# Fetching and turning the first adjacency pieces during the projection stage of a graph-attention kernel, with all loops written out

### What is the reference?

```python
# N = 8192 rows, D = 512, F = 64, HID = 1024; adj is 8192 x 8192 int32
h = layernorm(x, ln1_g, ln1_b)
Wh = h @ W
f_src, f_dst = Wh @ a[:F, 0], Wh @ a[F:, 0]
e = f_src[:, None] + f_dst[None, :]
e = where(e >= 0, e, 0.2 * e)
att = softmax(where(adj > 0, e, -9e15), axis=1)
x = x + (att @ Wh) @ fc_w.T + fc_b
h2 = layernorm(x, ln2_g, ln2_b)
m = gelu(h2 @ fc1_w.T + fc1_b)
out = x + m @ fc2_w.T + fc2_b
```

### What was edited?

The hardware loops are written out on all engines. In the x stage, x is turned on TensorE as it lands, not normalised: the mean is taken out through the weights (a second sum of `wx` is subtracted from them), and the projected rows are multiplied by the inverse deviation. Six pieces of the adjacency of block 0 are fetched into the place of `uv` during the x stage, converted by halves between the copies of the turned x, and five of them are transposed there; signs of its first four slots are made there too, after the first 512 scores have gone through DRAM. Pieces 6 and 7 go to the ring when x has left it. The high and low parts of the MLP weights are made one a slot from slot 4 of block 0 to slot 4 of block 1, groups 2 and 3 of `uv` in slots 1 and 5, and in block 0 ScalarE makes two of four signs, not one. Some buffers no longer share memory, and increments of semaphores that nobody waited for are gone.

```diff
+    EARLY = 6
+    EARLY_AFTER = {3: 0, 5: 1, 8: 2, 10: 3, 13: 4, 15: 5}
+    EARLY_BYTES = {5: 0, 7: 1, 9: 2, 11: 3, 14: 4}
+    EARLY_TURN = {6: 0, 8: 1, 10: 2, 12: 3, 15: 4}
+    EARLY_SIGNS = {10: 0, 12: 1, 13: 2, 15: 3}
     BYTES = 2
     CR = 4
 
-    def w_chunks(j):
-
-        return range(j, j + 1) if j < 12 else range(2 * j - 12, min(2 * j - 10, 16))
+    def w_chunk(n, j):
+
+        return {(0, j): j - 4 for j in range(4, 16)}.get((n, j), {(1, j): 11 + j for j in range(1, 5)}.get((n, j)))
...
+        return range(1 if n and b in (3, 4, 5) else 2, 4)
...
+        adj_early = uv[:].rearrange("p t c -> p (t c)").bitcast(I32)[:, 0:2048 * EARLY]\
+            .rearrange("p (s w) -> p s w", s=EARLY)
...
-            with sp.Fori(1, 4) as i:
-                for u in range(4):
-                    used = in_register(sp, 16 * i + (4 * u - 12))
-                    sp.wait_ge(x_turned, used)
-                    load_xin(4 * i + u, u)
-
-
-            sp.wait_ge(wh_ready, NBL)
-            for q in range(4):
-                sp.dma_start(s_dram[0:1, QC * q:QC * q + QC].rearrange("a (b p k) -> (a p) b k", p=Q, k=4),
-                             s_tab[Q * q:Q * q + Q, :].rearrange("p (b k) -> p b k", k=4)).then_inc(s_stored, 16)
-            sp.wait_ge(s_stored, 64)
-            sp.dma_start(snat, s_dram.rearrange("a (t p) -> (a t) p", p=P)).then_inc(s_landed, 16)
-
-            def load_srows(n):
-
-                sp.dma_start(srows[:, n % 2, :], s_dram[0:1, bass.ds(n * 512, 512)].to_broadcast([P, 512]))\
-                  .then_inc(srow_landed, 16)
-
-            load_srows(0)
...
+            load_early(0)
+            for b in range(4, NBL):
+                sp.wait_ge(x_turned, 4 * b - 12)
+                load_xin(b, b % 4)
+                if b in EARLY_AFTER:
+                    load_early(EARLY_AFTER[b])
+                if b == 9:
+
+                    sp.wait_ge(wh_ready, 4)
+                    sp.dma_start(*s_rows_of(0, 0, 4)).then_inc(first_s_stored, 16)
+                    sp.wait_ge(first_s_stored, 16)
+                    load_srows(0)
+            for i in range(EARLY, EARLY + RING):
+                sp.wait_ge(x_turned, 4 * (12 + i % RING) + 4)
+                load_piece(0, i)
...
+            def early_bytes(i, half):
+
+                if not half:
+                    act.wait_ge(early_landed[i], 64)
+                    if i >= BYTES:
+                        act.wait_ge(turned, i + 1 - BYTES)
+                cols = slice(1024 * half, 1024 * half + 1024)
+                done = act.activation(byte_ring[:, i % BYTES, cols].bitcast(I8), adj_early[:, i, cols], ACT.Sign,
+                                      scale=-1.0, bias=0.5)
+                if half:
+                    done.then_inc(bytes_ready, 1)
+
+            def early_sign(b, k):
+
+                if b == 0 and k == 2:
+                    act.wait_ge(srow_landed, 16)
+                if k == 2:
+                    act.wait_ge(wh_ready, b + 1)
+                done = act.activation(sbi[:, b, :, k], srows[:, 0, :], ACT.Sign, bias=d_tab[:, 4 * b + k:4 * b + k + 1])
+                if k == 3:
+                    done.then_inc(act_signs, 1)
+
+            def piece(b, u):
+
                 for k in range(4):
+                    if b == 0 and k == 3:
+                        act.wait_ge(prep_sums, 1)
                     move_xT(b, k)
-                if more:
+                    if b in EARLY_BYTES and k in (0, 2):
+                        early_bytes(EARLY_BYTES[b], k // 2)
+                    if b in EARLY_SIGNS and k in (1, 3):
+                        early_sign(EARLY_SIGNS[b], 2 + k // 2)
...
-            with act.Fori(1, 3) as i:
-                for u in range(4):
-                    piece(4 * i + u, u)
-            for u in range(4):
-                piece(12 + u, u, more=False)
-                if u < RING:
-                    load_piece(0, u)
...
             parts(0)
+            to_bytes(0, 6)
             parts(1)
-            to_bytes(0, 0)
-            to_bytes(0, 1)
-            parts(2)
-            load_next(0, 0)
-            load_next(0, 1)
-            to_bytes(0, 2)
-            to_bytes(0, 3)
-            take_signs(0, 0)
-            load_next(0, 2)
-            load_next(0, 3)
-            take_signs(0, 1)
-            act.wait_ge(table_step, 8)
-            act.activation(ab_tab[:], ab_tab[:], ACT.Exp).then_inc(exps_done, 1)
-            take_signs(0, 2)
-
-            act.activation(rstd[:, 0, :], mhalf[:], ACT.Gelu)
-            to_bytes(0, 4)
-            to_bytes(0, 5)
-            parts(3)
-            load_next(0, 4)
...
+            def piece(b, u, landed):
+
+                pe.wait_ge(xin_landed[u], landed)
                 for k in range(4):
-                    if k < 2:
-                        pe.wait_ge(xhat_done, 2 * b + (k + 1))
-                    else:
-                        pe.wait_ge(xhat_act, 2 * b + (k - 1))
-                    for c in range(KC):
-                        at = 512 * k + P * c
-                        mm = pe.transpose(turn[:, k % 2, P * c:P * c + P], xin[u][:, at:at + P], ident[:])
-                    mm.then_inc(x_turned, 1)
+                    if k == 3:
+                        pe.wait_ge(stats_step, b + 1)
+                    turn_x(b, u, k)
                     if k:
                         project_x(b, u, k - 1)
-                    elif before:
+                    else:
                         project_x(b - 1, u - 1, 3)
-
-                if before:
-                    pe.wait_ge(wh_ready, b)
-
-            piece(0, 0, False)
+                    if k == 0:
+                        pe.wait_ge(wh_ready, b - 1)
...
-            with pe.Fori(2, NB) as n:
+            for n in range(2, NB):
...
-            def normalise(b, u):
+            dve.wait_ge(prep_sums, 2)
+            prep.wait()
+            prep.did(dve.scalar_tensor_tensor(wx, rowp[:, 1, 0:66].unsqueeze(1).to_broadcast([P, KC, F + 2]), -1.0 / D, wx,
+                                              ALU.mult, ALU.add))
+
+            def keep_wh(b, u):
+
                 dve.wait_ge(rstd_ready, b + 1)
-                for k in range(2):
-                    xt = xin[u][:, D * k:D * k + D]
-                    dve.tensor_scalar(xt, xt, mv[:, u % 2, k, 0:1], rstd[:, u % 2, k:k + 1], ALU.subtract, ALU.mult)\
-                       .then_inc(xhat_done, 1)
-
-            def keep_wh(b, u):
-
                 dve.wait_ge(wh_done, b + 1)
                 got = rowp[:, u % 2, 0:264].rearrange("p (k f) -> p k f", k=4)
-                dve.tensor_tensor(whs[:, bass.ds(4 * b, 4), :], got[:, :, 0:F],
+                dve.tensor_tensor(wh_scaled[:, u % 2], got, rstd[:, u % 2, :].unsqueeze(2).to_broadcast([P, 4, F + 2]), ALU.mult)\
+                   .then_inc(wh_step, 1)
+                dve.wait_ge(wh_step, b + 1)
+                dve.tensor_tensor(whs[:, bass.ds(4 * b, 4), :], wh_scaled[:, u % 2, :, 0:F],
                                   crow[:, 0:F].unsqueeze(1).to_broadcast([P, 4, F]), ALU.add)
-                dve.tensor_scalar(s_tab[:, bass.ds(4 * b, 4)], got[:, :, F], crow[:, F:F + 1], None, ALU.add)
-                dve.tensor_scalar(d_tab[:, bass.ds(4 * b, 4)], got[:, :, F + 1], crow[:, F + 1:F + 2], None,
-                                  ALU.add).then_inc(wh_ready, 1)
+                dve.tensor_tensor(sd_tab[:, :, bass.ds(4 * b, 4)].rearrange("p v t -> p t v"), wh_scaled[:, u % 2, :, F:F + 2],
+                                  crow[:, F:F + 2].unsqueeze(1).to_broadcast([P, 4, 2]), ALU.add).then_inc(wh_ready, 1)
...
+            for b in range(NBL):
+                if b + 2 < NBL:
+                    stats(b + 2, (b + 2) // 4, (b + 2) % 4)
+                if b in EARLY_TURN:
+                    turn_piece(0, EARLY_TURN[b])
+                if b in EARLY_SIGNS:
+                    own_signs(0, EARLY_SIGNS[b])
+                keep_wh(b, b % 4)
+                if b == 3:
+                    dve.wait_ge(wh_ready, 4)
+                    tab.did(dve.tensor_scalar(nd_tab[:, 0:16], d_tab[:, 0:16], -1.0, None, ALU.mult))
+                    tab.wait()
+            dve.wait_ge(wh_ready, NBL)
...
+            masks(0, 0)
             dve.wait_ge(exps_done, 1)
 
-            uv_rows(0)
-            uv_rows(1)
-            dve.wait_ge(wsum_done, 1)
-            turn_piece(0, 0)
-            turn_piece(0, 1)
-            uv_rows(2)
-            turn_piece(0, 2)
-            turn_piece(0, 3)
-            own_signs(0, 0)
-            masks(0, 0)
-            row_tables()
-            own_signs(0, 1)
+            uv_rows(0, 0)
             masks(0, 1)
-            own_signs(0, 2)
-            uv_rows(3)
+            uv_rows(0, 1)
+            turn_piece(0, 5)
+            uv_rows(0, 2)
+            uv_rows(1, 0)
+            masks(0, 2)
+            uv_rows(1, 1)
+            masks(0, 3)
+            uv_rows(1, 2)
             for j in range(16):
                 slot(0, j, halves=0)
```

(139 more changed lines are left out.)

225 lines of the change are left out of this document (93 added, 132 removed).

### What does the profiler show before the change?

The page is one execution under the profiler, slowest core; times in us unless marked ns, Lnnn a source line. Parts: engine busy times, 40 slices in busy tenths (PEclk is TensorE's granted clock), DMA queues, the critical chain, the costliest instruction groups (busy, mean ns, idle before and its releaser), DMA issues.

```text
span 1752.9 us, 40014 instructions
## 1 busy us (share of the span) xinstructions
PE 1627.2 (93%) x14105; PEld 1494.4 (85%) x14105; DVE 1282.6 (73%) x2429; ACT 1200.5 (68%) x1524; POOL 78.3 (4%) x202
## 2 busy tenths in 40 slices
PE   4882768999999999999999999999999999999998
PEld 4872657998999989899989899898999998989977
DVE  5757778877777777778777777777777877777553
ACT  3656668777777777777777677777777777777322
POOL 2210000000000000000000000000000000000000
PEclk9995889999999999999999999999999999999999
DMA  7738999897988888797979788787879787988110
GB/s 171 174 88 188 248 232 264 195 212 192 221 201 203 207 198 204 198 216 183 211 192 217 191 221 200 201 212 197 200 204 212 185 212 189 219 205 201 34 37 24
DMA packets 176793, 331.22 MB, mean 189 GB/s; under 512 B 22400, under 2 KB 22592, under 8 KB 174528
## 3 DMA queue, kind: packets, MB, share of 16 engines
q1 hardware_dynamic: 101312, 185.65, 42.4%
q10 hardware_dynamic: 75264, 142.64, 34.5%
HBM read 311.41 MB, written 16.81 MB: 187 GB/s over the span
## 4 chain that ended last, share of the span: by engine, by line
PE 84%; DMA 7%; ACT 3%; issue 3%; DVE 2%; ACTq 1%; SPq 0%; DVEq 0%
PE acc L712 18%; PE acc L714 18%; PE turn L756 7%; PE turn L758 7%; PE turn L757 7%; PE rowp L767 7%; PE rowp L768 7%; PE rowp L769 6%; DMA adj_ring<-in_adj 5%; PE rowp L659 2%; PE turn L745 1%; PE turn L673 1%; PE turn L735 1%; ACT byte_ring L524 1%; PE turn L736 1%
## 5 line engine op out<-in xcount | busy, mean ns | idle before, releaser
L712 PE MATMUL acc<-uv,edges 128*128 128x195 bf16 x4096 | 741.0, 250 | 56.5 <-DVE edges L1013 47.8
L714 PE MATMUL acc<-uv,signs 128*128 128x195 bf16 x4096 | 739.0, 251 | 0.0
L524 ACT ACTIVATE byte_ring<-adj_ring 128x2048 int8<-128x2048 int32 x256 | 486.2, 1900 | 77.2 <-DMA adj_ring<-in_adj 38.3
L712 PEld LDWEIGHTS acc<-uv,edges 128*128 128x128 fp8e4 x4096 | 407.4, 99 | 117.9 <-issue 116.8
L535 ACT ACTIVATE signs<-srows,d_tab 128x512 int8 (+1 forms) x541 | 428.3, 868 | 37.1 <-issue 32.6
L714 PEld LDWEIGHTS acc<-uv,signs 128*128 128x128 fp8e4 x4096 | 405.3, 99 | 1.0
L584 ACT ACTIVATE m_f<-turn,c 128x256 f32<-128x256 f32 x256 | 121.1, 473 | 346.3 <-PE turn L758 346.2
L756 PE MATMUL turn<-h2h,w1h 128*128 128x256 f32 x1024 | 303.6, 296 | 16.2 <-issue 13.4
L758 PE MATMUL turn<-h2h,w1l 128*128 128x256 f32 x1024 | 289.2, 282 | 0.0
L757 PE MATMUL turn<-h2l,w1h 128*128 128x256 f32 x1024 | 287.5, 281 | 0.0
L997 DVE TENSOR_SCALAR signs<-srows,nd_tab 128x512 uint8 (+1 forms) x483 | 221.8, 512 | 36.4 <-PE acc L714 36.3
(11 more groups left out here) (124 smaller groups left out, 1416.7 us busy)
## 6 DMA issues: line engine op xcount, KB each, us to landing
adj_ring<-in_adj ACTq DMA_DIRECT2D x512, 256.0 KB, 4.9
adj_ring<-in_adj SPq DMA_DIRECT2D x512, 256.0 KB, 4.1
xnext<-in_x SPq DMA_DIRECT2D x32, 512.0 KB, 5.2
out_rows<-xrows SPq DMA_DIRECT2D x32, 512.0 KB, 6.1
adj_ring<-in_x ACTq DMA_DIRECT2D x16, 256.0 KB, 5.4
adj_ring<-in_x SPq DMA_DIRECT2D x16, 256.0 KB, 5.2
srows<-f_src_rows SPq DMA_DIRECT2D x16, 256.0 KB, 5.8
xrows<-in_fc_wT SPq DMA_DIRECT2D x16, 256.0 KB, 8.7
```

The source lines that it names most:

```text
L524: act.activation(byte_ring[:, at, :].bitcast(I8), adj_ring[:, slot, :], ACT.Sign, scale=-1.0, bias=0.5)\
L712: pe.matmul(acc[:, s, 0:PART], eb[:, (b // 4) % 2, b % 4, P * s:P * s + P, k], uv[:, c, 0:PART], start=(c == 0), stop=(c == NT - 1), skip_ ...
L714: mm = pe.matmul(acc[:, s, PART:2 * PART], sbm[:, b % CR, P * s:P * s + P, k], uv[:, c, PART:2 * PART], start=False, stop=(c == NT - 1), s ...
```

### How fast was the old version?

| what | value |
|---|---|
| median of three runs | 1764.29 us |
| the profiled execution's own time | 1754.84 us |
| its span in the trace | 1752.9 us |
| TensorE matmuls busy | 1627.2 us (93%) |
| VectorE busy | 1282.6 us (73%) |
| ScalarE busy | 1200.5 us (68%) |
| moved by DMA | 331.22 MB, 189 GB/s in the mean |
| mean granted TensorE clock | 0.981 of full speed |

### Did it help?

The edit saved 2.7% of the run time.

The kernel takes 1715.2 us after the change (median of four runs, 1711.63 to 1720.76), and 1763.64 us before it (median of four, 1758.52 to 1765.44). The ratio is 0.9734 with a 95% interval of 0.9708 to 0.9759. The profiled execution of after took 1711.63 us, with a span of 1709.9 us; the span before was 1752.9 us, so the two traces differ by 43.0 us.

What follows compares the result with a forecast made beforehand. The prediction took TensorE to bound the kernel from about 300 us on, so the change could only bring that moment forward and remove idle time behind it. 10 + 32 - 5 + 13 = 50 of 1764.3 gave 1714 us, between 1695 and 1739.

Steps and rivals of the forecast that it cites:

- x stage ends earlier: Projection of x: without normalising, transfers and TensorE become about equal; end near 112 us, not 122.1, 10 us earlier.
- from its end to piece 8 of block 0: Between x stage and block 0: pieces 0 to 7 already on chip, about 35 us left before piece 8, 32 less.
- given back from there to the first MLP product: Block 0: its slots carry a second ScalarE sign and two groups of weights, giving back 5 us.
- loops written out: Loop turns: unrolling takes away TensorE's idle of 1 us at each of 13 turns, 13.4 us in all.
- The rival that the longer program would leave engines waiting for instructions: All 14 blocks: some 5 us of instruction waiting each, costing 70 us, ending near 1785; chance of slower 0.05.
- What bounds the kernel: From about 300 us on: TensorE is the bound, and the remaining some 1450 us is the same work in order.

### Why the prediction came out as it did

The time was forecast at 1714 us and measured at 1715.2, but this is a sum in which one step failed and another is explained only in part by its reason. That it came so close is partly luck. The forecast gain was 50 us; the medians differ by 48.4 us and the two traces by 43.0, since the traced executions lie below their medians by different amounts. By the two traces, the 43.0 us are made up as follows. The main cause of the gain is the second line, the shorter way from the end of the x stage into block 0, 32.2 us: 17.1 us of it go with the six adjacency pieces fetched early and 13.3 with the later place of the weight groups. The loops follow with 12.4 us.

| step | forecast us | measured us |
|---|---|---|
| x stage ends earlier | 10 | 0.3 |
| from its end to piece 8 of block 0 | 32 | 32.2 |
| given back from there to the first MLP product | -5 | -1.9 |
| loops written out | 13 | 12.4 |

**The x stage failed as a step.** It was to end 10 us earlier, since x is no longer normalised by VectorE and ScalarE and transfers and TensorE would come out about equal. The first half is so: with x turned as it lands and no early pieces, the stretch from the request for x piece 6 to the end of the stage took 71.0 us, not 80.5 (70.3 and 70.5 in two kernels with the same x stage). Before, ScalarE normalised part of x between its copies of the turned x, and TensorE waited for it in that stretch 12 times, 7.9 us in all; without the normalising it waited 0.8 us. The loops of the x stage were written out in the same edit, and the two were not tried apart. But with the early pieces the stretch took 76.8 us. Of the 5.8 us more, 4.0 go with one wait of SyncE, for the stored scores: SyncE sent 512 scores to DRAM behind queued pieces of x and adjacency and did nothing for 10.2 us (6.0 to 6.4 us in the three kernels without early pieces), so half of an x piece was asked for 6.3 us late; VectorE waited 6.79 us for that piece and TensorE 3.02 us for VectorE. With that one wait moved two pieces back, the stretch took 72.8 us and the kernel 1708.35 us. The other 1.8 us stay open: the transfers, conversions and transposes of the early pieces share the stage, and were not tried apart. The last 3.3 us were lost at the start of the run: piece 6 was asked for at 45.76 us and not at 42.42, in an execution whose first matmuls ran at about half rate until 39 us, not 30 (last section). So 9.5 - 5.8 - 3.3 leaves 0.4, measured 0.3. The Trainium skill, page "DMA: Bandwidth & Descriptors", section "Rules for kernel authors", says, of overlapping a transfer with compute, to issue the DMA early and to wait on its semaphore late; the trace agrees, with 4.0 us of the x stage for one wait moved.

**The step to piece 8 has the right size for half of its reason.** The forecast laid all 32 us on eight pieces being on chip already, with only two groups of attention weights left ahead of piece 8. With all of block 0 sent through the ring again, the weight groups, the early signs and the written-out loops kept as changed, and the first masks on VectorE behind two groups of weights, piece 8 was still 15.1 us nearer to the x stage than before (46.8 us behind it, not 61.9), and the kernel took 1719.43 us. Of these 15.1, 13.3 are the place of the weight groups: with the groups put back, one ahead of the first conversion and the others ahead of the requests for pieces 2, 3 and 6, piece 8 came 60.1 us behind the x stage and the kernel took 1734.74 us. There the first conversion started 7.3 us later, and ScalarE's requests for the next pieces, which stood behind one more group in its program, 14.6 us later; the transfers moved 34 GB/s from 120 to 140 us, and with the later groups 194 GB/s. The early pieces bring the other 17.1 us, and give 5.8 back in the x stage. Early pieces without the later groups were not run, so the split holds for this order of taking things back. That the scores no longer go through DRAM ahead of the first pieces was worth nothing with the groups put back: putting that trip back too gave 1735.63 us beside 1734.74, as ScalarE came to the first conversion only 14.9 us behind the x stage. With the later groups it comes there at 7.6 us, and what the trip would cost then is not shown. The forecast also read its row one piece off, the conversion at 189.57 us being that of piece 9; piece 8 was at 184.79. Counted to piece 9, the gain behind the x stage is 33.8 us, so this moved the sum little.

**The term given back was too large.** Block 0's fuller slots were to cost 5 us. From the conversion of piece 8 to the first MLP product the trace has 109.4 us before and 111.4 after, some 1.9 more; counted from piece 9, whose row the forecast used, it is 3.5 more. In both traces the transfers are at their fullest there, with a DMA share of 1.05 and 1.06 from 200 to 220 us.

**The loops** were forecast at 13.4 us from TensorE's idle time at 13 loop turns. The stretch behind the first MLP product is 12.4 us shorter, and the loops over the middle blocks written out alone, in the kernel before, took 14.7 us off (1747.24 us beside 1761.96), and its trace is 14.7 us shorter behind that product. So the rest of the change costs some 2 us there, for which no run gives the cause. The rival that the longer program would leave engines waiting for instructions did not come about: TensorE is busy for 100.00 of 100 us from 400 to 500 us, where it was busy for 98.93.

**What bounds the kernel** was read rightly. Behind the first MLP product TensorE sets the time: all five traced kernels that share the changed code of that part, with their first MLP product between 257.4 and 288.4 us, take 1446.1 to 1447.4 us from there, so what was gained ahead of it reached the end in full.

### What carries over to other kernels?

When the first pieces of a stage come late, look at what stands ahead of the first conversion, and between a conversion and the request for the next piece, on the engine that issues both, before spending memory on fetching earlier. Here the later place of the weight groups alone brought piece 8 13 us nearer, and six pieces fetched ahead 17 us, less 6 that they cost the stage they were hidden in. In measured time the groups were worth 15 us (1734.74 and 1719.43 us); the early pieces 4 to 7 us (two intervals that overlap), and 11 us with SyncE's wait moved (1719.43 and 1708.35 us). A queue that also feeds a busy stage should not wait for the landing of its own small store; put other requests between the store and the wait. A loop turn of 1 us on the engine that bounds the kernel costs its full time at each turn, and a view of that engine's waits shows it as one row.

### What did the runs show that was not expected?

The first matmuls run at about half rate, for a length that differs between executions of the same code. Timeline of TensorE, rows of the projection of x, first in the changed kernel with the early pieces taken back:

```profile
28.38 1.81 PE L718 MATMUL rowp<-m_f,xT 128*128 128x66 f32 x8
...
30.79 1.00 PE L718 MATMUL rowp<-m_f,xT 128*128 128x66 f32 x8
```

and in the one in which the weight groups are put back in their old place besides, whose x stage is the same program:

```profile
43.57 1.81 PE L718 MATMUL rowp<-m_f,xT 128*128 128x66 f32 x8
...
47.44 1.01 PE L718 MATMUL rowp<-m_f,xT 128*128 128x66 f32 x8
```

Eight matmuls take 1.81 us and then 1.00 us, from about 31 us on in the one and from 46 us on in the other; in after it was at 39 us. The x stage ended at 112.5 and 119.4 us, and the whole difference was there when x piece 6 was asked for, at 41.5 and 48.9 us. Over the five traced kernels that turn x as it lands, with early pieces or without, the slow rate ends at about 31, 34, 39, 41 and 46 us, and piece 6 is asked for at 41.5, 43.9, 45.8, 46.2 and 48.9 us, in the same order. A comparison of absolute times in the trace would have laid 7 us on the experiment. The windows of the second kernel do not show it in the clock's column, which reads 1.00 on both sides, only in the number of matmuls:

```profile
26.00:44.00 18.00, 17.81 (x87) 17.81 (x87) 10.47 (x30) 3.77 (x7) 3.11 (x4) 1.00 0.40 94
44.00:60.00 16.00, 16.00 (x141) 16.00 (x141) 10.98 (x30) 6.99 (x12) 3.62 (x6) 1.00 0.72 170
```

The Trainium skill, page "TensorE: Matmul & The Clock Gate", section "Part 1: The HAM clock gate", names 1.2 and 2.4 GHz as the two levels of this clock and warns that the trace's events of it have been seen to be unreliable; the durations here agree with the lower level ahead of the step and the higher one behind it, and the column of the granted clock with the warning. Not every such stretch is missing from the column: with only the middle loops written out, the rate fell a second time, from 42 to about 52 us, and there the column reads 0.53 from 42 to 50 us. What ends the slow rate earlier in one execution than in the other was not tried.
